# Attention: the first pass for the row maxima takes three of six partial products and runs in pairs in the two halves of the array

## The edit

The first pass uses only the first three of the six partial products (48 rows in place of 96). The three products of every other 512-key chunk, and of all queries, are kept in a second copy on partitions 64 to 111, so that two first-pass matmuls, of neighbouring chunks, stand side by side in the two row halves of the array. The copies are made by DMA in each head; they lie in the buffer that held the attention's output, and the output is gathered in place of the values instead and written to its buffer by the division at the end. A pair waits until both of its banks are free. TensorE's order in a step becomes two scores, a pair, a score, the turns, the product with the values, a pair, the fourth score; ScalarE moves its copies between the second and third exponential, VectorE its output sum between the second and third reduction. The zeroing of the scratch arrays is queued behind the last of the copies.

```diff
+    LEADING = 3 * HD
+    LOW = P // 2
+    o_sb = v_sb
+    second = out_sb[:, 0:4 * S // D, :].rearrange("q n c -> q (n c)").bitcast(BF16).rearrange("q (x p s) -> q x p s", x=4, p=2)
+    k_low, q_low = second[LOW:LOW + LEADING, 0], second[LOW:LOW + LEADING, 1]
...
+            def move_keys(n, p):
+                sp.wait_ge(kept.sem, kept.at(n, 3))
+                sp.dma_start(k_low[:, p, :].rearrange(moved_keys, two=2, w=W)[:, :, 1, :],
+                             k_t[0:LEADING, p, :].rearrange(moved_keys, two=2, w=W)[:, :, 1, :]).then_inc(k_moved.sems[p], 32)
+
+            def move_queries(n, p, g):
+                sp.wait_ge(kept.sem, kept.at(n, 1 + 3 * g))
+                part = slice(g * TG * P, (g + 1) * TG * P)
+                sp.dma_start(q_low[:, p, part], q_t[0:LEADING, p, part]).then_inc(q_moved[g].sems[p], 32)
+
+            def step(n, h, p, j, left, first):
+                c, g = divmod(j, GS)
+                if g == 2:
+                    if c == 1 and left >= 1:
+                        move_keys(n + 1, 1 - p)
+                    if c == 2 and left >= 1:
+                        move_queries(n + 1, 1 - p, 1)
+                    if c == 3 and left >= 2:
+                        move_queries(n + 2, p, 0)
...
+            heads(step)(sp)
             zero_slots(nc, sp, zeros, slots_x, slots_y, zeroed)
             sp.wait_ge(zeroed, 16 * ZEROINGS)
...
                 if i == 0:
                     pe.wait_ge(kept.sem, kept.at(n, 3))
+                    pe.wait_ge(k_moved.sems[p], k_moved.at(n, p))
+                    pe.wait_ge(q_moved[0].sems[p], q_moved[0].at(n, p))
                 if i == ITEMS // 2:
                     pe.wait_ge(kept.sem, kept.at(n, 4))
-                pe.wait_ge(reduced.sem, reduced.at(n, freed(p, i)))
-                pe.matmul(ps_m[bank(p, i)][:, :], q_t[0:PAIRS, p, tile * P:(tile + 1) * P],
-                          k_t[0:PAIRS, p, c * W:(c + 1) * W], start=True, stop=True).then_inc(max_scores.sem, 1)
+                    pe.wait_ge(q_moved[1].sems[p], q_moved[1].at(n, p))
+                pe.wait_ge(reduced.sem, reduced.at(n, max(freed(p, i), freed(p, i + 1))))
+                pe.matmul(ps_m[bank(p, i)][:, :], q_t[0:LEADING, p, tile * P:(tile + 1) * P],
+                          k_t[0:LEADING, p, c * W:(c + 1) * W], start=True, stop=True).then_inc(max_scores.sem, 1)
+                pe.matmul(ps_m[bank(p, i + 1)][:, :], q_low[:, p, tile * P:(tile + 1) * P],
+                          k_low[:, p, (c + 1) * W:(c + 2) * W], start=True, stop=True).then_inc(max_scores.sem, 1)
...
-                for q in range(GK):
-                    if left >= 0:
-                        score(n, p, j, q)
-                    if q < QI - 1:
-                        seek(q)
+                if left >= 0:
+                    score(n, p, j, 0)
+                    score(n, p, j, 1)
+                seek(0)
+                if left >= 0:
+                    score(n, p, j, 2)
...
-                seek(QI - 1)
+                seek(2)
+                if left >= 0:
+                    score(n, p, j, 3)
...
+            def exponentials(n, p, j, first, last):
+                for i in range(j * GK + first, j * GK + last):
+                    act.wait_ge(scores.sem, scores.at(n, i + 1))
+                    act.wait_ge(pv.sem, pv.at(n, j - RING + 1))
+                    nc.scalar.activation(prob[:, i % (RING * GK), :], ps_s[bank(p, i)][:, :],
+                                         ACT.Exp, scale=SCALE).then_inc(expd.sem, 1)
...
                 if left >= (1 if j + LEAD >= STEPS else 0):
-                    for q in range(QI):
+                    for q in range(QI // 2):
                         reduce(*item(n, p, j, q))
                 if g == 1 and not (first and c == 0):
                     output(*previous(n, c))
+                if left >= (1 if j + LEAD >= STEPS else 0):
+                    for q in range(QI // 2, QI):
+                        reduce(*item(n, p, j, q))
...
-            out = o_sb[:, :, :].rearrange("q n (h d) -> q (n h) d", h=H)
-            v.tensor_tensor(out, out, sums[:, :, :].rearrange("q n h -> q (n h)").unsqueeze(2).to_broadcast([P, NT * H, HD]),
+            out, total = [sb[:, :, :].rearrange("q n (h d) -> q (n h) d", h=H) for sb in (out_sb, o_sb)]
+            v.tensor_tensor(out, total, sums[:, :, :].rearrange("q n h -> q (n h)").unsqueeze(2).to_broadcast([P, NT * H, HD]),
                             ALU.mult).then_inc(divided, 1)
```

More of the change, by code:

```diff
@@ L389, in _, with phase_attention @@
             staged(act, N, keep)
-def phase_attention(nc, sems, qk_sb, v_sb, o_sb, ident, ident_bf, zeros, slots_x, slots_y, zeroed):
+def phase_attention(nc, sems, qk_sb, v_sb, out_sb, ident, ident_bf, zeros, slots_x, slots_y, zeroed):
     PARTS = 3
@@ L467, in phase_attention @@
         divided = ph.sem("divided")
+        k_moved = ph.transfers("k_moved")
+        q_moved = [ph.transfers(f"q_moved{g}_") for g in range(2)]
         block = ph.block()
@@ L512, in _ @@
         def _(sp):
+            k_moved.prime(sp)
+            for moved in q_moved:
+                moved.prime(sp)
+            moved_keys = "q (c two w) -> q c two w"
+            def move_keys(n, p):
[15 more added lines that the diff above has]
+                        move_queries(n + 2, p, 0)
+            move_queries(0, 0, 0)
+            move_keys(0, 0)
+            move_queries(0, 0, 1)
+            move_queries(1, 1, 0)
+            heads(step)(sp)
             zero_slots(nc, sp, zeros, slots_x, slots_y, zeroed)
@@ L725, in _ @@
             turn_queries(0, 0, 1)
-            for i in range(QI * LEAD):
+            for i in range(0, QI * LEAD, 2):
                 first_pass(0, 0, i)
@@ L760, in step @@
                 if left >= 0:
[L761 to L765, removed]
+                    exponentials(n, p, j, 0, 2)
                 if g == 0 and not (first and c == 0):
@@ L776, in step @@
                     keep_max(*following(n, p, c))
+                if left >= 0:
+                    exponentials(n, p, j, 2, GK)
             keep_queries(0, 0, 0)
```

## The computation

```python
q = apply_rotary(q, emb)
k = apply_rotary(k, emb)
scores = jnp.einsum('bhtd,bhsd->bhts', q, k) / math.sqrt(hd)
attn = jax.nn.softmax(scores, axis=-1)
out = jnp.einsum('bhts,bhsd->bhtd', attn, v)
```

## Where the time went without the edit

| | before |
|---|---|
| median of 3 runs | 4899.56 us |
| lowest and highest | 4894.02, 4902.05 us |
| the profiled execution, its own time | 4901.03 us |
| its span | 4899.3 us |
| TensorE matmul busy, whole span | 3650.6 us (75%) |
| VectorE busy | 2669.8 us (54%) |
| ScalarE busy | 2172.6 us (44%) |
| GpSimd busy | 1180.9 us (24%) |

### Its profile

One profiled execution on the slowest core, in us unless ns is written; L12 is line 12 of the kernel. 1 busy time (PEld: TensorE's weight loads), 2 busy tenths in 40 slices (PEclk: granted clock), 3 DMA queues, 4 the chain that ended last, 5 costly groups with the idle time before them and its releaser, 6 DMA issues. The chain is left out here.

```text
span 4899.3 us, 113349 instructions
## 1 busy us (share of the span) xinstructions
PE 3650.6 (75%) x37077; PEld 1961.3 (40%) x37079; DVE 2669.8 (54%) x5646; ACT 2172.6 (44%) x4523; POOL 1180.9 (24%) x2238
## 2 busy tenths in 40 slices
PE   6699999999999995505959444702655589599999
PEld 3233333333333332403636222502544456344478
DVE  5688888888888884801212365485135444333433
ACT  0177777777777784302424222301434322153322
POOL 3422122122121210172000562073421133211000
PEclk8799999999999997757979776555755599799999
DMA  1310000000000003043353332333522200130053
GB/s 46 146 66 0 0 0 0 1 0 0 0 0 1 1 1 86 22 146 99 120 172 121 94 116 89 120 99 112 181 75 58 74 26 0 60 140 0 9 203 124
DMA packets 262812, 319.44 MB, mean 65 GB/s; under 512 B 34144, under 2 KB 183904, under 8 KB 262624
## 3 DMA queue, kind: packets, MB, share of 16 engines
q1 hardware_dynamic: 250336, 283.90, 18.2%
q0 software_dynamic: 12288, 33.57, 2.1%
HBM read 181.59 MB, written 135.79 MB: 65 GB/s over the span
## 5 line engine op out<-in xcount | busy, mean ns | idle before, releaser
L800 DVE TENSOR_REDUCE att_maxes<-att_ps_m 128x1 f32<-128x512 f32 x2048 | 1288.4, 684 | 303.0 <-PE att_ps_m L659 301.6
L764 ACT ACTIVATE att_prob<-att_ps_s 128x512 f32<-128x512 f32 x2048 | 1061.4, 603 | 321.9 <-PE att_ps_s L669 311.8
L669 PE MATMUL att_ps_s<-att_q_t,att_k_t 99*128 99x512 bf16 x2048 | 778.7, 381 | 22.1 <-ACT att_prob L764 13.8
L659 PE MATMUL att_ps_m<-att_k_t,att_q_t 96*128 96x512 bf16 x2048 | 788.1, 385 | 2.2 <-DVE att_maxes L800 0.2
L680 PE MATMUL att_ps_o<-att_prob,att_v_h 128*32 128x512 f32 x4096 | 566.3, 604 | 0.1
L659 PEld LDWEIGHTS att_ps_m<-att_k_t,att_q_t 96*128 96x128 bf16 x2048 | 199.0, 97 | 635.0 <-DVE att_maxes L800 508.4
L1368 DVE TENSOR_TENSOR experts_h<-experts_gs,experts_ps_g 128x128 f32<-128x128 f32 x192 | 55.4, 288 | 530.0 <-ACT experts_gs L1349 389.3
L573 POOL CAST att_max_parts<-att_neg_max 128x4 bf16<-128x4 f32 x128 | 24.8, 194 | 1218.7 <-DVE att_neg_max L807 1218.7
L669 PEld LDWEIGHTS att_ps_s<-att_q_t,att_k_t 99*128 99x128 bf16 x2048 | 199.4, 98 | 245.8 <-ACT att_prob L764 54.4
L1321 PE MATMUL experts_ps_g<-w_gu,experts_x_t 128*128 x768 | 223.6, 415 | 54.7 <-issue 39.1
L1584 PE MATMUL comb_ps_p<-comb_w_s,comb_h_t 128*128 128x512 f32 (+1 forms) x256 | 109.3, 588 | 131.6 <-DVE comb_pr L1539 123.2
(11 more groups left out here) (346 smaller groups left out, 6336.2 us busy)
## 6 DMA issues: line engine op xcount, KB each, us to landing
slots_x<-zeros SPq DMA_DIRECT2D x97, 256.0 KB, 3.3
experts_xs<-slots_x SPq DMA_DIRECT2D x48, 512.0 KB
slots_y<-experts_y SPq DMA_DIRECT2D x48, 512.0 KB
logits_t<-sstat_logit SPq DMA_DIRECT2D x64, 256.0 KB
xf_t<-logits_t SPq DMA_DIRECT2D x8, 2048.0 KB
proj<-comb_pr SPq DMA_DIRECT2D x8, 1600.0 KB
mix_pr<-proj SPq DMA_DIRECT2D x32, 400.0 KB
w_d<-in_L_ffn_wd SPq DMA_DIRECT2D x2, 4096.0 KB
```

Of the source, the lines that this page charges most:

```text
L659: pe.matmul(ps_m[bank(p, i)][:, :], q_t[0:PAIRS, p, tile * P:(tile + 1) * P], k_t[0:PAIRS, p, c * W:(c + 1) * W], start=True, stop=True).t ...
L669: pe.matmul(ps_s[bank(p, i)][:, :], k_t[0:ROWS, p, tile * P:(tile + 1) * P], q_t[0:ROWS, p, chunk * W:(chunk + 1) * W], start=True, stop=T ...
L764: nc.scalar.activation(prob[:, i % (RING * GK), :], ps_s[bank(p, i)][:, :], ACT.Exp, scale=SCALE).then_inc(expd.sem, 1)
L800: v.tensor_reduce(maxes[:, p, tile, c:c + 1], ps_m[bank(p, i)][:, :], X, ALU.max).then_inc(reduced.sem, 1)
```

## On the chip

Run time went up by 1.2%.

The changed kernel takes 4957.95 us (median; 4946.34 to 4967.32), against 4899.82 us for the kernel before beside it: a ratio of 1.0122, with a 95% interval of 1.011 to 1.0134. The change makes the kernel slower by 58 us. It lies outside the range that was forecast, on the other side.

A forecast was written before the change was run, and what follows sets the result against it. TensorE was taken to bound the attention; 0.39 us saved by pairs less 0.27 for shape changes, plus 0.03 for lifted stalls, gave 0.15 us times 512 steps, 77 us. Predicted 4823 us, range 4700 to 4940.

The forecast's parts named there:

- What bounds the stage: Attention, 300 to 1800 us: TensorE bounds it, busy 1473.65 of 1500 us at clock 1.00; at most 0.61 us a step can go.
- The failed step: TensorE's new order in each attention step: it lifts stalls worth some 0.03 us a step.
- The price of a pair: First-pass matmuls: two pairs save 0.39 us a step; three more shape changes at about 0.09 each cost 0.27, leaving 0.12.
- the 0.15 us a step: Each attention step: 0.12 us from pairs plus some 0.03 from lifted stalls, times 512 steps, 77 us gained.
- The rival that was named: Shape changes into row halves cost 0.17 us each, 0.68 against 0.39 saved a step; about 5020 us; slower given 0.19.
- The zeroing and the moved copies: Zeroing, 66 us of queueing, hides behind about 22 steps and the division, within a few us; small copies wait four steps.

## Looking back

### Why the prediction was wrong

The forecast was a gain of 0.15 us in each of 512 steps, 77 us, to 4823 us. The kernel takes 4957.95 us, 58 us more than before. The main cause is ScalarE's new order of work at the turn of the loop: with the same instructions in the same order and only the place where ScalarE's loop turns back moved by one exponential, the kernel takes 4902.09 us, what it took before the change (ratio 1.0008, 0.9998 to 1.0017).

- **What bounds the stage: right, but incomplete.** TensorE was busy 98% of the time at full clock, and the forecast took its list of work as the whole time of a step. It read one step and multiplied by 512. The loop turns back 14 times, and the turn was not in the sum at all.
- **The failed step: the new order was taken to lift stalls (0.03 us a step) and to make none.** ScalarE stands idle at each turn of its loop in both kernels (at one turn 1.83 and 1.07 us before, 2.25 and 0.99 us after). Before the change the turn fell where ScalarE waited 1.30 us for TensorE anyway, so that a turn cost 1.3 us in the mean. The new order puts TensorE's fourth score behind the product with the values, and moves ScalarE's wait (1.24 us) ahead of the fourth exponential, while the loop still turns behind it. The stall now adds to the wait, TensorE runs out of freed PSUM banks (its scores wait 0.59 and 2.11 us at such a turn), and a turn costs 7.0 us in the mean. 14 turns at 5.7 us more are 80 us. With the loop turning inside the wait, ScalarE's 1.25 + 2.25 us are 1.86, and a turn costs 2.4 us in the mean.
- **The clock takes a share of that.** At one such turn TensorE was busy for 0.78 of 2.99 us, and the next 9.09 us had a granted clock of 0.50 instead of 1.00; the clock fell at all 14 turns. With the turn moved into the wait it stayed at 1.00 from 300 to 1800 us. With only ScalarE's copy of the output moved, it fell at 8 of 14 turns: these cost 5.5 to 7.0 us, the other six 4.0 to 4.3. So an estimate, from that run, is that some 4 of the 7.0 us are the stall and what goes with it, and some 3 the clock.
- **The order and not the row halves.** With the new order and full products of 96 rows in place of the pairs the kernel takes 4984.42 us, and a turn costs 3.9 to 6.8 us: the pairs give back some 26 us of what the order costs.
- **The copies of turned data between the second and third exponential are the smaller part of the cause.** Moving the copy of the keys back at the turn alone gave 4946.66 us, 11 less than the changed kernel, and the clock still fell at 8 of 14 turns: the stall reaches TensorE without it.
- **The gain of the undisturbed steps: eaten by a second new wait.** A head gained only 0.5 us instead of the forecast 2.4. ScalarE's copy of the output, moved up behind the second exponential, waited 0.62 to 0.70 us for the product with the values in undisturbed steps looked at (0.19 to 0.27 before), and one score in four steps came 0.51 us late for it. With this copy behind the third exponential and the turn inside the wait, the kernel takes 4841.6 us (0.9894, 0.9874 to 0.9913), and a head is 2.4 us shorter than before, 0.15 us a step. The copy alone gives 4883.21 us.
- **The price of a pair: right; the 0.15 us a step: right by luck.** A pair's halves start 0.01 us apart and a change of shape costs 0.10 us (0.09 forecast). The Trainium skill, "TensorEngine Tiling (Array Packing)", Key Properties, says that changing the tiling mode drains the engine; the 0.10 us agrees. So two pairs and their changes of shape are worth the forecast 0.12 us a step. But the first pair of each step waits 0.09 us for a PSUM bank, until VectorE has read a tile of the pair before it, a wait that was not in the sum, and in steps without other waits only 0.03 to 0.04 us are gained. The rest, some 0.11 us a step in the mean, comes from waits that the new order lifts: TensorE's for ScalarE's copy of the maxima and for VectorE's sum of the output. The forecast had 0.03 for these.
- **The sum, put right (estimates, over 512 steps):** pairs less their wait for a bank 20 us gained, waits lifted 56 gained, the output's copy 60 lost, the turns 80 lost. That is 64 us of loss, where the attention grew by 68.7 us and the kernel by 58.
- **The rival that was named was not the one.** A price of 0.17 us for each change of shape into row halves is refuted by the 0.10 us. (Four changes at 0.17 against 0.39 saved, in 512 steps, would have given some 5050 us and not the 5020 that was stated.) It was not a price of the row halves that took the gain, but the waits above.
- **The zeroing and the moved copies: right.** The zeroing of the scratch arrays issues its last transfer at 1969.8 us, and the division at the end of the attention starts at 1971.0. The first score comes 3.7 us later (232.6 against 228.9 us), with the wait for the first moved copies now ahead of the first pass.

The Trainium skill, "Runtime: NRT & Kernel Launch", Instruction fetch mechanics, says that a taken branch breaks the sequential prefetch of instructions, and that a target outside the two pages at hand must be fetched before execution goes on. ScalarE's 1.83 and 2.25 us at the turn, at the same place in every pass, would fit that, and so would TensorE's 2.42 us at a turn with the loop body three times as long; no run here separates the fetch from the branch's other costs.

### What to carry to other kernels

A stall that a profile shows in both versions can be free in one and dear in the other: look where the loop of each engine turns back, and whether the engine waits there anyway. When a change moves an engine's wait, move the turn of its loop along with it (worth 56 us of 4958 here), and put work that waits for a long product behind the work that doesn't (worth 60 us more). A pair of products in row halves between products of the full array saves next to nothing (0.32 + 0.10 us against 2 x 0.22), and loses that again when it waits for its two banks (0.09 us here); it pays where the shape has to change in any case, as behind the product with the values, where it costs 0.32 us against 0.44. And when a forecast number comes out, compare its terms one by one: here two errors of 0.09 and 0.08 us a step stood against each other.

### What was not expected of the hardware

- The turn of a loop cost ScalarE two stalls, of about 2 us and, two instructions later, of 1 us.
- Three microseconds in which TensorE did little (0.78 us busy) were followed by 9 us at half the clock, in a stage that ran at 1.00 between the turns.
- A loop body three times as long made the kernel before slower (1.0026, 1.0014 to 1.0039): with ten turns fewer it saved 1.8 us in the attention, as TensorE now stopped at each turn by itself, for 2.42 and 1.79 us at one of them.
- The routing stage behind the attention, with no edit there, took 69.7 us before and after the change, 77.1 with the long body in either kernel, and 76.4 with the new order and full products, whose loop body is no longer than the changed kernel's. What lengthens it stays open.
